# Keys and queries of the last two quads by one level of Strassen (seven half-size products), with the high and low parts of the weight sums made in step 5

### Which function is being tuned?

```python
def layer(x, adj, Wq, bq, Wk, bk, Wv, bv):            # both layers
    q, k, v = x @ Wq + bq, x @ Wk + bk, x @ Wv + bv    # split into 8 heads
    scores = einsum('bqhd,bkhd->bhqk', q, k) / 8 + mask(adj)
    return einsum('bhqk,bkhd->bqhd', softmax(scores), v)

x = layernorm(x + layer0(x, adj) @ Wo + bo)
x = layernorm(x + layer1(x, adj))
```

### Which lines change?

In steps 6 and 7 keys and queries are made by `keys_and_queries`: 7 parts for each of the two instead of 8, a part being 12 products of 128x128 weights on 256 columns. Sums of weight quarters are made by GpSimd in steps 1 and 2, kept in DRAM, loaded again in step 5, and split into high parts by ScalarE (end of step 5) and low parts by VectorE and GpSimd (start of step 6). Sums of input quarters are made by VectorE in steps 5 and 6, with high parts by ScalarE and low parts by GpSimd. High parts of the plain inputs of quads 6 and 7 move from VectorE to ScalarE. ScalarE takes four parts of each result out of PSUM with the bias added, and VectorE adds the rest.

```diff
+            def part(bank, ws, xs, first=False, last=False):
+                for m in range(2):
+                    cols = slice(m * P, (m + 1) * P)
+                    for c in range(2):
+                        parts = [(ws[0], xs[0]), (ws[0], xs[1]), (ws[1], xs[0])]
+                        for n, (wp, xp) in enumerate(parts):
+                            done = pe.matmul(ring[bank][:, m * T // 2:(m + 1) * T // 2], wp[:, c, cols], xp[:, c, :],
+                                             start=(first and m == 0 and c == 0 and n == 0), stop=last,
+                                             skip_group_check=True)
+                return done
...
+                part(Y_BANK["k"], w("k", 0, 0), x(0, 0), first=True).then_inc(part_done["k"], 1)
...
+                part(Y_BANK["q"], w("q", 0, 0), x(0, 0), first=True).then_inc(part_done["q"], 1)
+                pe.wait_ge(masked_set, 2 * QB * s)
+                part(X_BANK["k"], w("k", 1, 0), x(0, 1), first=True, last=True).then_inc(part_done["k"], 1)
...
+                part(X_BANK["q"], w("q", 1, 0), x(0, 1), first=True, last=True).then_inc(part_done["q"], 1)
+
+                bank_free(0)
+                pe.wait_ge(xs_lo_set, 4 * z + 1)
+                pe.wait_ge(ws1_lo_set, 1)
+                part(Z_BANK["k"], w_sum("k", 0), x_sum(0), first=True)
+                bank_free(1)
+                pe.wait_ge(ws1_lo_set, 2)
+                part(Z_BANK["q"], w_sum("q", 0), x_sum(0), first=True)
+
+                pe.wait_ge(xs_lo_set, 4 * z + 3)
+                pe.wait_ge(ws_lo_set, 1)
+                pe.wait_ge(part_set["k"], 4 * z + 1)
+                part(Y_BANK["k"], w_sum("k", 1), x_sum(1)).then_inc(part_done["k"], 1)
...
+                pe.wait_ge(total_set["k"], 3 * z + 1)
+                between(range(2))
+
+                pe.wait_ge(xs_lo_set, 4 * z + 4)
+                pe.wait_ge(total_set["k"], 3 * z + 2)
+                part(Z_BANK["k"], w("k", 1, 1), x_sum(3), last=True).then_inc(part_done["k"], 1)
+                pe.wait_ge(total_set["q"], 3 * z + 2)
+                part(Z_BANK["q"], w("q", 1, 1), x_sum(3), last=True).then_inc(part_done["q"], 1)
+
+                between(range(2, NC))
+
+            def projected_whole(s):
+                z = s - SEVEN
+                for n in ("k", "q"):
+                    pe.wait_ge(part_set[n], 4 * z + 4)
+                    pe.wait_ge(total_set[n], 3 * z + 3)
...
```

ScalarE:

```diff
+            def parts_out(s):
+                part_out(s, "k", 1, 0, 0)
+                part_out(s, "q", 1, 0, 0)
+                if s < LAST:
+                    x_high(s + 1, 0)
+                    x_high(s + 1, 1)
+                part_out(s, "k", 2, 0, 1)
+                part_out(s, "q", 2, 0, 1)
+                part_out(s, "k", 3, 1, 1)
+                part_out(s, "q", 3, 1, 1)
+                if s < LAST:
+                    x_high(s + 1, 2)
+                    x_high(s + 1, 3)
+                part_out(s, "k", 4, 1, 0)
+                part_out(s, "q", 4, 1, 0)
...
                 values_out(s, 0)
+                if by_seven(s + 1):
+                    sum_high(s + 1, 0, 0)
+                    sum_high(s + 1, 1, 2)
+                    sum_high(s + 1, 2, 1)
+                    sum_high(s + 1, 3, 3)
...
-                if la == 1:
+                if la == 1 and s < SEVEN:
                     carry_attention(act, a, 2)
                     carry_attention(act, a, 3)
+                if s == SEVEN - 1:
+                    act.wait_ge(k_done, NC * SEVEN)
+                    act.wait_ge(q_done, NC * SEVEN)
+                    weight_sum_high("k", 3)
+                    weight_sum_high("q", 3)
+                    for j in range(3):
+                        weight_sum_high("k", j)
+                        weight_sum_high("q", j)
```

VectorE:

```diff
+            def input_sums(s):
+                z = s - SEVEN
+                dve.wait_ge(x_lo_set, QB * s + QB)
+                dve.tensor_tensor(sum_of(0), raw_quarter(1, 0), raw_quarter(1, 1), ALU.add).then_inc(xs_sum, 1)
...
+            def total(n, bank, i, j):
+                for m in range(2):
+                    last = dve.tensor_tensor(projected(n, i, j, m), part_bank(n, bank, m), projected(n, i, j, m), ALU.add)
+                last.then_inc(total_set[n], 1)
...
+            def step_by_seven(s):
+                a, f = s - 1, s - 2
+                if s == SEVEN:
+                    weight_sum_low("k", 0, 3)
+                    weight_sum_low("q", 0, 4)
+                    weight_sum_low("k", 3, 1)
+                    weight_sum_low("q", 3, 2)
+                finish_start(f, 0)
+                finish_start(f, 1)
+                invert_sums(a, 3)
+                turn_blocks(a, 2)
+                finish_end(f, 0)
+                finish_end(f, 1)
+                turn_blocks(a, 3)
+                total_of_two(s, "k")
+                total_of_two(s, "q")
+                finish_start(f, 2)
+                total_below(s, "k")
+                total_below(s, "q")
+                finish_start(f, 3)
+                if s > SEVEN:
+                    finish_end(f, 2)
+                total_beside(s, "k")
+                total_beside(s, "q")
+                if s == SEVEN:
+                    finish_end(f, 2)
+                if s < LAST:
+                    finish_end(f, 3)
+                    input_sums(s + 1)
```

GpSimd:

```diff
             def step(s):
...
+                if s == SEVEN:
+                    weight_sum_low("k", 1, 5)
+                    weight_sum_low("q", 1, 6)
+                    weight_sum_low("k", 2, 7)
+                    weight_sum_low("q", 2, 8)
...
+                if by_seven(s + 1):
+                    sum_low(s + 1, 0, 0)
+                    sum_low(s + 1, 1, 2)
+                    sum_low(s + 1, 2, 1)
+                    sum_low(s + 1, 3, 3)
...
                 normalise_probs(s, 1)
+                if s in (1, 2):
+                    weight_sums("k" if s == 1 else "q")
                 normalise_probs(s, 2)
```

More of the change, by code:

```diff
@@ L64, in adj_resnorm_kernel @@
         w_next = {n: nc.dram_tensor(f"w_next_{n}", (D, D), F32, kind="Internal").ap() for n in SECOND}
+        w_sums = {n: nc.dram_tensor(f"w_sums_{n}", (D, D), F32, kind="Internal").ap() for n in ("k", "q")}
         slots = ["k", "q", "v", "o"]
@@ L72, in adj_resnorm_kernel @@
         xt_lo = [sb(f"xt_lo{i}", [P, NC, T], F32R) for i in range(2)]
-        x_raw = [sb(f"x_raw{b}", [P, D]) for b in range(QB)]
+        x_raw_all = sb("x_raw", [P, QB, D])
+        x_raw = [x_raw_all[:, b, :] for b in range(QB)]
+        xs_hi = sb("xs_hi", [P, 4, 2, T // 2], F32R)
+        xs_lo = sb("xs_lo", [P, 4, 2, T // 2], F32R)
         q_full = sb("q_full", [P, NC, T])
@@ L131, in adj_resnorm_kernel, with quarter, in_blocks @@
         V_BANK = [7, 4, 5, 6]
+        def quarter(t, k, n):
+            return t[:, 2 * k:2 * k + 2, n * T // 2:(n + 1) * T // 2]
+        def in_blocks(t):
+            return [t[:, i, :].rearrange("p (c n) -> p c n", c=2) for i in range(NC)]
+        full = {"k": k_full, "q": q_full}
+        ws_raw = {n: [quarter(full[n], *at) for at in ((0, 0), (1, 1), (0, 1), (1, 0))] for n in ("k", "q")}
+        o_hi, o_lo, spare = in_blocks(w_hi["o"]), in_blocks(w_lo["o"]), in_blocks(att_hi)
+        ws_hi = {"k": o_hi[0:3] + [quarter(w_hi["k"], 0, 1)], "q": [o_hi[3], spare[0], spare[1], quarter(w_hi["q"], 0, 1)]}
+        ws_lo = {"k": o_lo[0:3] + [quarter(w_lo["k"], 0, 1)], "q": [o_lo[3], spare[2], spare[3], quarter(w_lo["q"], 0, 1)]}
+        Y_BANK = {"k": 4, "q": 5}
+        X_BANK = {"k": 7, "q": 6}
+        Z_BANK = {"k": 0, "q": 1}
         k_in = [sem(f"k_in{u}") for u in range(NC)]
@@ L189, in adj_resnorm_kernel @@
         epsilon_set = sem("epsilon_set")
+        xs_sum = sem("xs_sum")
+        xs_hi_set = sem("xs_hi_set")
+        xs_lo_set = sem("xs_lo_set")
+        ws_in = {n: sem(f"ws_in_{n}") for n in ("k", "q")}
+        early_in = {n: sem(f"early_in_{n}") for n in ("k", "q")}
+        ws_sum = {n: sem(f"ws_sum_{n}") for n in ("k", "q")}
+        ws_out = sem("ws_out")
+        ws_hi_set = sem("ws_hi_set")
+        ws1_lo_set = sem("ws1_lo_set")
+        ws_lo_set = sem("ws_lo_set")
+        part_done = {n: sem(f"part_done_{n}") for n in ("k", "q")}
+        part_set = {n: sem(f"part_set_{n}") for n in ("k", "q")}
+        total_set = {n: sem(f"total_set_{n}") for n in ("k", "q")}
         deviation_set = sem("deviation_set")
@@ L202, in adj_resnorm_kernel, with by_seven @@
         FIRST_LAYER = QB * G
+        SEVEN = G + 2
+        def by_seven(s):
+            return SEVEN <= s <= LAST
         V_LAST = QB * LAST + QB - 1
@@ L279, in raw_of, with raw_quarter, sum_of, projected @@
             return x_raw[b]
+        def raw_quarter(i, k):
+            return (x_raw_all[:, 2 * i:2 * i + 2, :].rearrange("p b m -> p (b m)")
+                    .rearrange("p (r k m) -> p r k m", k=2, m=2 * SQ)[:, :, k, :])
+        def sum_of(j):
```

(198 more changed lines are left out.)

58 lines of the change are left out of this document (43 added, 15 removed).

### Where does the old version spend its time?

The page is one execution under the profiler, slowest core; times in us unless marked ns, Lnnn a source line. Parts: engine busy times, 40 slices in busy tenths (PEclk is TensorE's granted clock), DMA queues, the critical chain, the costliest instruction groups (busy, mean ns, idle before and its releaser), DMA issues.

```text
span 384.7 us, 7478 instructions; the slowest of 8 cores (383.7 to 384.7 us)
## 1 busy us (share of the span) xinstructions
PE 376.3 (98%) x2442; PEld 316.6 (82%) x2442; DVE 254.3 (66%) x937; ACT 213.7 (56%) x699; POOL 178.3 (46%) x175
## 2 busy tenths in 40 slices
PE   8999999999999999999999999999999999999993
PEld 7888888988888888888888898888888888888783
DVE  3557750778734869508499677891499529839975
ACT  2377952692334952329964279133495339628653
POOL 2414693145555448554209637663057404513751
PEclk9999999999999999999999999999999999999997
DMA  6699292029867084697533674556728581862884
GB/s 167 181 256 343 51 206 73 3 61 157 257 182 220 10 211 124 174 228 243 113 107 88 186 186 129 115 150 156 201 49 231 159 219 30 216 168 83 210 257 166
DMA packets 54231, 61.20 MB, mean 159 GB/s; under 512 B 6528, under 2 KB 38016, under 8 KB 54144
## 3 DMA queue, kind: packets, MB, share of 16 engines
q1 hardware_dynamic: 49872, 58.36, 56.5%
q10 hardware_dynamic: 4320, 2.36, 2.5%
HBM read 27.93 MB, written 15.73 MB: 113 GB/s over the span
## 4 chain that ended last, share of the span: by engine, by line
PE 96%; DMA 1%; DVE 1%; ACT 0%; issue 0%
PE ring L528 40%; PE ring L537 35%; PE ring L564 8%; PE ring L575 7%; PE ring L484 3%; PE ring L518 3%; DMA prob<-w_k 1%; PE ring L585 1%; DVE last_stats L1005 0%; DVE x_raw L1003 0%; DVE norm L987 0%; DVE x_raw L981 0%; ACT w_hi_k L734 0%; DVE x_raw L1012 0%; ACT deviation L861 0%
## 5 line engine op out<-in xcount | busy, mean ns | idle before, releaser
L1159 POOL TENSOR_TENSOR prob<-prob,inv_sum 128x512 f32<-128x512 f32 x64 | 66.9, 1071 | 101.1 <-DVE inv_sum L926 101.1
L918 DVE CUSTOM_DVE_ANT_0 prob<-ring,mask 128x128 f32<-128x128 f32 x256 | 55.3, 285 | 80.2 <-PE ring L564 80.2
L769 ACT ACTIVATE prob<-prob,neg_max 128x128 f32<-128x128 f32 x256 | 99.3, 402 | 11.6 <-DVE neg_max L918 11.6
L749 ACT ACTIVATE k_full<-ring,bk_col 128x512 f32<-128x512 f32 x32 | 37.3, 1215 | 62.7 <-PE ring L528 58.2
L769 ACT ACTIVATION_READ_ACCUMULATOR prob<-prob,neg_max 128x1 f32 x256 | 51.6, 202 | 0.0
L537 PE MATMUL ring<-w_hi_v,xt_hi 128*128 128x512 f32 x128 | 51.0, 398 | 0.0
L537 PE MATMUL ring<-w_hi_v,xt_lo 128*128 128x512 f32 x128 | 49.9, 390 | 0.0
L537 PE MATMUL ring<-w_lo_v,xt_hi 128*128 128x512 f32 x128 | 49.8, 389 | 0.0
L755 ACT ACTIVATE q_full<-ring,bq_col 128x512 f32<-128x512 f32 x32 | 21.7, 688 | 50.6 <-PE ring L528 50.6
L1144 POOL TENSOR_TENSOR xt_lo<-x_raw,xt_hi 128x512 fp32r<-128x512 f32 x28 | 39.2, 1420 | 15.2 <-DVE xt_hi L896 15.2
L528 PE MATMUL ring<-xt_hi,w_hi_k 128*128 128x512 f32 x112 | 43.7, 390 | 0.0
(11 more groups left out here) (95 smaller groups left out, 713.9 us busy)
## 6 DMA issues: line engine op xcount, KB each, us to landing
prob_t<-turned_early SPq DMA_DIRECT2D x64, 128.0 KB, 2.7
prob_t<-prob SPq DMA_DIRECT2D x64, 128.0 KB, 2.7
x_raw<-x_feat SPq DMA_DIRECT2D x28, 256.0 KB, 6.9
x_res<-x_tok SPq DMA_DIRECT2D x28, 256.0 KB, 5.1
x_feat<-x_turned SPq DMA_DIRECT2D x64, 64.0 KB, 2.1
x_tok<-x_res SPq DMA_DIRECT2D x16, 256.0 KB, 2.3
out<-x_res SPq DMA_DIRECT2D x12, 256.0 KB, 3.8
att_lo<-x_turned SPq DMA_DIRECT2D x24, 64.0 KB, 2.2
```

The lines of the kernel that those rows point to most:

```text
L749: act.activation(key_columns(m), key_bank_view(s, m), ACT.Identity, bias=bk_col[layer_of(s)][:, m:m + 1]).then_inc(k_set, 1)
L769: last = act.activation(prob[b][:, i, n, :], prob[b][:, i, n, :], ACT.Exp, bias=neg_max[b][:, i, n:n + 1], scale=-1.0, accum_out=row_sum[b ...
L918: last = dve.tensor_tensor_reduce(prob[b][:, i, n, :], score_bank(b, i)[:, n, :], mask[layer][:], -SCALE, BIG, ALU.add, ALU.min, neg_max[b ...
L1159: pool.tensor_tensor(prob[b][:, i], prob[b][:, i], inv_sum[b][:, i, :].unsqueeze(2).to_broadcast([P, NC, NODES]), ALU.mult).then_inc(norm_ ...
```

### What were the times without the change?

| | us |
|---|---|
| median of 3 runs | 386.62 (386.23 to 388.31) |
| profiled execution, own time | 386.54 |
| its span, slowest core | 384.7 |
| TensorE products busy | 376.3 (98%) |
| VectorE / ScalarE / GpSimd busy | 254.3 / 213.7 / 178.3 (66 / 56 / 46%) |
| chain that ended last | 96% TensorE |
| ScalarE, high part of 128x1024 weights (L743) | 1.11 each |
| VectorE, low part of 128x1024 weights (L889) | 1.22 each |
| VectorE, addition from PSUM of 128x256 (L1003) | 0.42 each |
| VectorE, addition in SBUF of 128x512 (L976) | 0.68 each |

### Faster or slower?

The kernel now needs 2.7% more time.

The changed kernel takes 1.0272 times as long as the one before (95% interval 1.0221 to 1.0323): 397.3 and 397.7 us against a median of 386.66 (lowest 386.23). That is 2.7% slower, about 10.5 us; the direction was forecast, the size was not: 397.2 us (1.0272 x 386.66) lies above the range's end of 392.5.

What follows compares the result with a forecast made beforehand. TensorE was taken as the bound, its shorter products saving 2.1 and 2.3 us. Late VectorE masks start step 7 3.7 us late and delay its scores about 3.5; discounted for overlaps, +3 us gives 389.6 us, range 383.0 to 392.5.

Steps and rivals of the forecast that it cites:

- the whole change at 3 us: Whole kernel: delays outweigh the products' savings, a net +3 us after a small discount, giving 389.6 us.
- A half-size product costs 0.117 us: TensorE, steps 6 and 7: 256-column products follow every 0.117 us, so 168 take 19.7 us, saving 2.1 and 2.3 us.
- TensorE stalls about 3 us at its fifth part: Step 6: TensorE wants the third weight-sum conversion at 294.7; its low part is ready near 297.7, about 3 us stall.
- VectorE's four low parts end at 299.5 and the masks, which began at 314.86 before, come at 319.5: VectorE, step 6: after the low parts, 12.2 us of old work, 12 additions and four input sums delay masks 4.7 us.
- the four conversions that leave VectorE: VectorE, step 6: conversions moving to ScalarE take 3.7 of the 16.5 us stretch from 287.02 to 303.53.
- Step 7 starts 3.7 us late: Start of step 7: first attention product needs a finished mask and moves from 317.4 to about 321.
- Step 7 adds nothing more: Step 7: 5 us of additions in a chain with 6.6 us idle; scores delayed about 3.5 us, 2.3 not recovered.
- a discount for overlaps: Final sum: the delays are discounted a little for overlaps, leaving +3 us.

### Why the prediction had the direction right and the size wrong

**The main cause.** The high and low parts of the weight sums are made too late, in step 5's tail and step 6's head. With these sixteen operations left out the median span of cores at full clock (mean granted clock above 0.98) fell from 393.65 to 384.70 us: 8.95 of the 9.6 to 9.75 us by which the change is slower. Moving only ScalarE's high parts ahead of its attention copies gave 5.15 of them back. The prediction named this cause, but put the whole change at 3 us. Two of its steps were too small: VectorE's masks came 4.9 us later than forecast, and step 7, which was to take no longer than before, took 1.4 to 3.9 us longer.

**A half-size product costs 0.117 us.** Mis-sized. Alone in the kernel before, 168 of them took 20.15 and 20.35 us, 0.12 each, and saved 3.1 us, not 4.4. The price had been taken from three gaps between four products. The Trainium skill's page "TensorE: Matmul & The Clock Gate", section "Back-to-back issue gap", states N/2.4 + 2.5 ns for an isolated product of N columns at the fast clock; an estimate by it is 109 ns for 256 columns and 216 for 512. The trace has 120 and 227: by the page's figures a step would save 2.4 us (estimate), 1.6 was measured, and the measurement decides.

**TensorE stalls about 3 us at its fifth part.** Right: 3.47 us on the slowest core, because ScalarE issues copies until 295.0 (forecast 295.3), its third high part ends near 296.8 (297.0) and the first low part near 297.5 (297.7).

**VectorE's four low parts end at 299.5 and the masks, which began at 314.86 before, come at 319.5.** The step that failed. The low parts ended at 301.5, and the masks stood at 324.38. The sum had priced VectorE's operations as if it worked alone. While GpSimd made its own four low parts, VectorE's third and fourth and the addition behind them took 1.78 us each instead of 0.69, 3.3 us in a chain that had no gap to absorb them, and later the last input sum took 1.64 instead of 0.69 while GpSimd made the low part of the inputs' sums (0.95 more; no run takes this one apart). With GpSimd's four parts left out the three operations took 0.69 us and the median span fell by 2.5 to 3.05 us. A further 1.1 us is a misreading: the four conversions that leave VectorE were counted as 3.7 us, but took 2.6 in that stretch before, 0.75 for the later two and 1.84 for the first two:

```profile
292.55 1.84 DVE L896 CAST xt_hi<-x_raw 128x512 fp32r<-128x512 f32 x2
```

The three terms come to 5.3 us where the masks were 4.9 later than forecast; the rest of the chain was 0.4 us shorter than summed.

The Trainium skill's page "SBUF — State Buffer", section "Who interferes with whom", states that a VectorE instruction with two SBUF inputs contends with a GpSimd instruction that reads SBUF, and that the ports they share are an exclusive lock. The trace agrees: the three slow VectorE operations ended at 299.82, 301.53 and 303.22, each 0.55 us behind the end of a GpSimd one (299.27, 300.98 and 302.67), as if each ran only when that was done.

**Step 7 starts 3.7 us late.** It started near 329.0, 8.0 us late: the first attention product waits for the first masks, begun at 324.38 and not at 319.5, and started at 325.36 where 321 had been forecast. The mechanism was right and the size followed from the step before.

**Step 7 adds nothing more.** Wrong too. The prediction had the scores of step 7 delayed by 3.5 us, hardly other than its start, and its total of 3 was smaller still, as it gave a discount for overlaps. Step 7 took 28.6 us to its scores instead of 24.7 on the slowest core and 26.1 to 27.4 on the others, though its products alone should have saved 1.6. On the slowest core TensorE waited 1.1 us for ScalarE's first output (behind exponentials that began at 325.3, not 316.0) and 3.3 for VectorE's additions; on the others 1.1 and 0.8 to 2.1. VectorE, late and with extra work, didn't catch up in this step, and no discount was due.

**The clock.** The prediction left out what an idle TensorE does to its clock: on the slowest core, after 3.47 us idle, the granted clock was 0.50 for 5.6 us, and 26 products took that long where the full clock needs 3.1: 2.5 us lost. The Trainium skill's page "TensorE: Matmul & The Clock Gate", section "What's actually happening", has these two levels, 1.2 GHz after idling and 2.4 GHz when busy; the trace agrees, with 0.50 and 1.00 granted. But it cost nothing here. With the wait filled by 30 unused products the clock stayed at 1.00 and the median span was 394.55, not below 393.65. And on one core of the changed kernel itself, where TensorE idled only 2.4 us, the clock stayed at 1.00 and the masks began at 323.96, against 323.98 on a core whose clock fell to 0.52. VectorE, not TensorE, was on the path.

**What stays open.** With the split of the weight sums left out the kernel is at 384.7, and short products alone in the kernel before reach 380.8. The 3.9 us between lie in what else the change brings, the additions, the sums of inputs and the later copies of the attention in steps 6 and 7 among it. They were not divided. With SyncE's attention copies moved ahead of its probability copies the median span was 393.85, so that order is not the cause in the middle of the cores. The 0.9 us by which the filled wait made the kernel slower are open too, and so is how much of the 8.95 us is lateness and how much the sixteen operations' own time: the change of order (5.15) and GpSimd's parts left out (2.5 to 3.05) were not run together.

### What carries over to other kernels?

Work that takes 3 us off a saturated engine is lost if what it needs is made on engines that have slack on average but none at that moment: lay the new operations into the order of each engine, add them up without gaps, and compare the end with the first instruction that needs them. Operations that need only data that is there early (here the split of weight sums) belong in an earlier gap, not at the head of the step that uses them; one change of order on ScalarE gave 5 us back. Where VectorE's operations with two SBUF inputs overlap with GpSimd's, price them at GpSimd's pace (here 1.7 us each instead of 0.6), and read a cause on several cores before trusting the slowest one.

### What did the runs show of the hardware that was not expected?

- A VectorE operation on 128x512 fp32 with two SBUF inputs took 0.69 us alone and 1.78 us while GpSimd subtracted tiles of that size (1.74 us each, its first one 1.35).
- After 3.47 us without a product the granted clock of TensorE was 0.50 for the next 5.6 us although products were issued without a gap; with 30 products in the wait it stayed at 1.00, and so it did on a core that idled only 2.43 us. Since TensorE was not on the path, filling it won nothing.
- Products of 256 columns start 0.120 us apart and those of 512 0.227: the same number of columns costs 6% more in halves, which is nearly half of what seven parts instead of eight save (12.5%).
